# Clamping the variance on VectorE instead of ScalarE in a two-layer normalise-and-convolve kernel

## The chip, the cores and the metric

The kernel runs on one core of a Trainium2 chip. The metric is the device time of one execution in microseconds (us). A core has TensorE (PE, with its weight loads as PEld), VectorE (DVE), ScalarE (ACT), GpSimd (POOL) and SyncE (SP), which here issues the transfers. Each engine runs its own instructions in order, and they wait for each other through semaphores.

## What is computed

The input is x, 32 images of 384 channels of 56 x 56, in float32. Two layers, each a group normalisation (32 groups of 12 channels), a depthwise convolution, and an addition to what went in:

```python
def _gn(v, G=32, eps=1e-5):
    g = v.reshape(B_, G, C_ // G, H_, W_)
    m = jnp.mean(g, axis=(2, 3, 4), keepdims=True)
    s = jnp.var(g, axis=(2, 3, 4), keepdims=True)
    return ((g - m) / jnp.sqrt(s + eps)).reshape(v.shape)

# layer 0: global depthwise convolution over the rows, (56 x 1) taps, circular, with a position term and a bias
x = x + _L0_conv_ref(_gn(x), L0_conv_pe, L0_conv_weight, L0_conv_bias)
# layer 1: depthwise 3 x 3 convolution, padding 1
x = x + _L1_conv_ref(_gn(x), L1_conv_k)
```

## The kernel before

**Units.** The work is cut into 64 units: a group of 12 channels and half of the images (NB = 16). A unit's tile X[u % 6] is [128, 12, 16, 28] float32: the partitions hold the 56 image rows twice, once for the even and once for the odd columns, so that both convolutions become small matrix products over the rows. Six X tiles are in flight. Each normalised copy goes to one of three XN tiles.

**Phases and steps.** A phase v has 12 steps i = 0 to 11. In step n = 12 v + i TensorE does channel n of layer 0 (`layer0`, L410, into one of three banks conv0) and channel q = n - 30 of layer 1, in three parts: `centre(q)` (L377), which starts the sum in a bank of conv1, `neighbours(q - 1)` (L385) and `far_neighbours(q - 1)` (L393), which ends it. conv1 is two pairs of banks; a pair holds two channels. The program order within a step on TensorE is neighbours, centre, far neighbours, layer 0. L377 and L410 use one pair of array quadrants (rows and columns of the same half), L385 and L393 the other, so that the two streams run beside each other. In the text they are called the centre stream and the neighbour stream.

**VectorE.** It adds the finished banks back into X: `add_conv0` (L319) and, in every even step, `add_conv1` (L328), two channels at a time, which sets free the pair of conv1 banks that `centre` needs two steps later (semaphore x2_done). Between these it takes the layer-0 statistics of nine images a phase by BN_STATS (L275), sums the GAIN rows (L281), forms the variances (`variance`, L287 and L290 for layer 0 in step 3, L293 for layer 1 in step 9) and the reciprocals (`scale`, L301, in steps 4 and 10). VectorE's order within a phase is written out by hand in one loop. The L328 of step 4 stands right behind the layer-0 variance, the one of step 10 stands behind the layer-1 variance and one L319. They are called the early add and the late add.

**ScalarE.** It takes squares and sums of the other images by passes that accumulate (L535, L536 for layer 0, L539 for layer 1), in groups between which `squares` (L545), `mean` (L558, L561), `deviation` and `normalise` (L574, two images) stand. `deviation` is a Relu on the variance (L565), which guards the square root against a negative rounding error, and then the square root with eps as its bias (L567). L301 on VectorE waits for the latter.

**GpSimd** multiplies mean and scale into SHIFT (L659) and normalises 14 of the 16 images of a unit and layer, one TENSOR_SCALAR each (L663, 128x336). **SyncE** issues stores and loads of sixths of a unit: `store(u, p)` waits for the conv1 adds of that sixth (L192), and the load of the unit six later into a freed sixth stands behind it (L180). VectorE's first BN_STATS of a unit (step 3 of phase u - 2) waits until all six sixths have landed, and the layer-0 variance of that phase is behind it.

**Even and odd phases.** In even phases TensorE also does work for the next group's constant rows (L461, L464, L477), which goes on into step 0 of the odd phase behind.

```python
for v in PHASES:
    for i in range(CG):
        n = CG * v + i
        if i % 2 == 0:
            add_conv1((n - LAG) // 2 - 1)
        if i == 9 and exists(v - 1):
            variance(1, v - 1)
        if i % 3 != 1 and exists(v):
            add_conv0(n)
...
        if i == 3 and exists(v + 1):
            variance(0, v + 1)
```

Of the kernel before, what the change touches and what calls it, by code (L numbers as in the profile page):

```python
# [35 lines left out]
EARLY_SPLIT = {(0, 0): (6, 11), (0, 1): (6, 11)}  # L36
ACT_NORM = NB - 11
ADDS = 8

ONE = H  # L40
OUT = H + 1
# [6 lines left out]
ALU = mybir.AluOpType  # L48
ACT = mybir.ActivationFunctionType
# [7 lines left out]
def residual_convs(nc, x_h, w0_h, w1_h, marks_h, out_h):  # L57
    with ExitStack() as ctx:
        def sb(name, shape, dtype=F32):
            return ctx.enter_context(nc.sbuf_tensor(name, shape, dtype))  # L60
# [4 lines left out]
        def sem(name):  # L65
            return ctx.enter_context(nc.semaphore(name))
# [11 lines left out]
        VAR = [sb(f"VAR{l}", [128, NB]) for l in range(2)]  # L78
# [34 lines left out]
        var_ready = [sem(f"var{l}_ready") for l in range(2)]  # L113
        var_clamped = [sem(f"var{l}_clamped") for l in range(2)]
# [62 lines left out]
        def _(sp):  # L177
# [35 lines left out]
            def move_gain(u):  # L213
                sp.wait_ge(x1_done, ADDS * (u + 1))
                if u >= 1:
                    sp.wait_ge(gain_summed, u)
                sp.dma_start(GAIN[:].rearrange("c b v -> c (b v)"),
                             X[u % NX][ONE:SIDE + ONE + 1:SIDE].rearrange("p c b v -> p c (b v)")).then_inc(gain_moved, 16)
# [43 lines left out]
        def _(dve):  # L262
# [21 lines left out]
            def variance(l, u):  # L284
                dve.wait_ge(msq_ready[l], u + 1)
                if l == 0:
                    nc.vector.scalar_tensor_tensor(out=PSQ[:], in0=total0[:, :, 2], scalar=-1.0 / HALF, in1=MSQ[0][:],  # L287
                                                   op0=ALU.mult, op1=ALU.subtract).then_inc(part_ready, 1)
                    dve.wait_ge(part_ready, u + 1)
                    nc.vector.scalar_tensor_tensor(out=VAR[0][:], in0=total0[:, :, 0], scalar=-1.0 / HALF, in1=PSQ[:],  # L290
                                                   op0=ALU.mult, op1=ALU.add).then_inc(var_ready[0], 1)
                else:
                    nc.vector.scalar_tensor_tensor(out=VAR[1][:], in0=total1[:, :, 0], scalar=-1.0 / HALF, in1=MSQ[1][:],  # L293
                                                   op0=ALU.mult, op1=ALU.subtract).then_inc(var_ready[1], 1)

            def scale(l, u):
                dve.wait_ge(std_ready[l], u + 1)
                if u >= 2:
                    dve.wait_ge(xn_pool[l], u - 1)
                    dve.wait_ge(xn_act[l], u - 1)  # L300
                nc.vector.reciprocal(SCALE[l][u % 2][:], STD[l][:]).then_inc(scale_ready[l], 1)  # L301
# [34 lines left out]
# [9 lines that stand above are left out]
                    if i == 0 and exists(v + 1):  # L345
                        statistics(v + 1, 3)
                    if i == 7 and exists(v - 1):
                        sum_gain(v - 1)
                    if i == 3 and exists(v + 2):
                        statistics(v + 2, 0)  # L350
                    if i == 3 and exists(v + 1):
                        variance(0, v + 1)
                    if i == 4 and exists(v + 1):
                        scale(0, v + 1)
                        normalise_early(0, v + 1)
                    if i == 6 and exists(v + 2):
                        statistics(v + 2, 1)
                    if i == 8 and exists(v + 2):
                        statistics(v + 2, 2)
                    if i == 10 and exists(v - 1):  # L360
                        scale(1, v - 1)
                        normalise_early(1, v - 1)
# [149 lines left out]
        def _(act):  # L512
# [8 lines left out]
            def statistics(l, u, images):  # L521
                for b in images:
                    images_read[0] += 1
                    if b == 0:
                        if l == 0:
                            act.wait_ge(x_loaded[u % NX], 16 * PARTS * (u // NX + 1))
                        else:
                            act.wait_ge(x1_done, ADDS * (u + 1))
                        if u >= 2:
# [31 lines left out]
                nc.scalar.activation(MSQ[l][:], means[l], ACT.Square).then_inc(msq_ready[l], 1)  # L561

            def deviation(l, u):
                act.wait_ge(var_ready[l], u + 1)
                nc.scalar.activation(VAR[l][:], VAR[l][:], ACT.Relu).then_inc(var_clamped[l], 1)  # L565
                act.wait_ge(var_clamped[l], u + 1)
                nc.scalar.activation(STD[l][:], VAR[l][:], ACT.Sqrt, bias=TINY).then_inc(std_ready[l], 1)  # L567

# [38 lines left out]
            for v in PHASES:  # L607
# [4 lines left out]
                if v < EARLY and exists(v + 1):  # L612
                    squares(v + 1)
                    mean(0, v + 1)
                    deviation(0, v + 1)
                    normalise(0, v + 1)
# [10 lines left out]
                if v >= EARLY and exists(v + 1):  # L627
                    deviation(0, v + 1)
# [4 lines left out]
                if v < EARLY and exists(v - 1):  # L633
                    mean(1, v - 1)
                    deviation(1, v - 1)
# [96 lines left out]
```

## Time and profile before

| | before |
|---|---|
| median of 3 runs | 1303.46 us (1303.13 to 1307.39) |
| the profiled execution, its own time | 1307.42 us |
| its span | 1305.6 us |
| mean granted TensorE clock | 0.995 |
| busy: PE, PEld | 1261.4 us (97%), 751.3 us (58%) |
| busy: DVE, ACT, POOL | 1146.1 us (88%), 1142.8 us (88%), 1096.1 us (84%) |
| moved by the DMA queues | 402.74 MB, mean 308 GB/s |

The busy times are shares of one span and are not added up: all engines run beside each other. Matmuls are pipelined, so that a busy PE may still be waiting inside. A wait counts only where the engine that ends last has to take it, and so the rows below come mostly from the timeline of single phases.

### The profile page before, as it was taken

To read this page: it belongs to the slowest core of one execution; us is meant where nothing else is said; L and a number is where in the kernel's file an instruction comes from. 1 tells how busy PE (TensorE), PEld (TensorE's weight loads), DVE (VectorE), ACT (ScalarE), POOL (GpSimd) and SP (SyncE) were. 2 spreads that over 40 slices of the span, in tenths; PEclk is the share of its full clock that TensorE was granted. 3 is DMA by queue.
4 is the path that set the end of the run, shared out by engine and by line. 5 is a ranking of instruction groups with operands and counts; after the bars stand their busy time and mean duration, and the time that the engine had idled before them with its cause. 6 is when DMAs were issued, how large, how long until landed. Compare 5 with 4: busy or idle time off the path is not lost.

```text
span 1305.6 us, 42473 instructions
## 1 busy us (share of the span) xinstructions
PE 1261.4 (97%) x15104; PEld 751.3 (58%) x15104; DVE 1146.1 (88%) x1889; ACT 1142.8 (88%) x4676; POOL 1096.1 (84%) x1910
## 2 busy tenths in 40 slices
PE   3699999999999999999999999999999999999998
PEld 1245665655665565665565556556555656656665
DVE  6689998998998998999899999999999999989853
ACT  4589999999999999999999999999999999999740
POOL 1489889888988988988898898898889889889942
PEclk9899999999999999999999999999999999999999
DMA  9369999999999999999999999999999999998533
GB/s 370 143 217 326 322 318 324 335 338 318 327 318 327 334 333 323 329 322 328 324 327 334 328 332 318 333 316 339 337 331 325 317 334 327 329 328 315 190 144 156
DMA packets 123363, 402.74 MB, mean 308 GB/s; under 512 B 14992, under 2 KB 16656, under 8 KB 123152
## 3 DMA queue, kind: packets, MB, share of 16 engines
q1 hardware_dynamic: 123104, 400.02, 87.1%
q8 instruction: 120, 1.97, 0.6%
q14 instruction: 91, 0.75, 0.2%
q10 hardware_dynamic: 48, 0.01, 0.0%
HBM read 220.88 MB, written 176.16 MB: 304 GB/s over the span
## 4 chain that ended last, share of the span: by engine, by line
PE 88%; DMA 5%; DVE 4%; issue 1%; ACT 1%; SPq 1%; POOL 0%; DVEq 0%; POOLq 0%
PE conv L385 24%; PE conv L410 20%; PE conv L393 20%; PE conv L377 20%; DMA X<-x 4%; DVE ST L275 1%; DVE X L328 1%; DVE X L319 1%; PE sums L477 1%; DMA W<-w 1%; ACT SKIP L539 1%; SPq L180 0%; PE sums L427 0%; PE sums L445 0%; PE sums L425 0%
## 5 line engine op out<-in xcount | busy, mean ns | idle before, releaser
L663 POOL TENSOR_SCALAR XN<-X,NEG,SCALE 128x336 f32<-128x336 f32 x1776 | 1074.7, 634 | 69.1 <-PE conv L393 68.7
L385 PE MATMUL conv<-XN,W 64*56 64x448 f32 x3072 | 741.0, 540 | 0.0
L410 PE MATMUL conv<-XN,W 64*57 64x448 f32 x3072 | 727.9, 544 | 11.6 <-POOL XN L663 6.1
L377 PE MATMUL conv<-XN,W 64*56 64x448 f32 x3072 | 724.2, 540 | 2.5 <-DVE X L328 1.9
L393 PE MATMUL conv<-XN,W 64*56 64x432 f32 x3072 | 715.5, 527 | 0.0
L328 DVE TENSOR_TENSOR X<-conv,X 128x896 f32<-128x896 f32 x384 | 418.3, 1089 | 87.5 <-PE conv L393 81.1
L539 ACT ACTIVATE SKIP<-X 128x336 bf16<-128x336 f32 x1024 | 478.1, 470 | 0.0
L319 DVE TENSOR_TENSOR X<-conv,X 128x448 f32<-128x448 f32 (+1 forms) x512 | 429.6, 847 | 28.2 <-PE conv L410 21.1
L385 PEld LDWEIGHTS conv<-XN,W 64*56 64x56 f32 x3072 | 231.8, 127 | 115.2 <-issue 26.9
L393 PEld LDWEIGHTS conv<-XN,W 64*56 64x56 f32 x3072 | 233.1, 126 | 100.3 <-issue 25.3
L275 DVE BATCH_NORM_STATS2 ST<-X 128x6 f32<-128x336 f32 x593 | 265.9, 496 | 20.8 <-DMA X<-x 20.8
L410 PEld LDWEIGHTS conv<-XN,W 64*57 64x57 f32 x3072 | 211.5, 129 | 108.9 <-issue 74.6
L377 PEld LDWEIGHTS conv<-XN,W 64*56 64x56 f32 x3072 | 201.3, 126 | 81.9 <-issue 56.9
L535 ACT ACTIVATE SKIP<-X 128x336 bf16<-128x336 f32 x431 | 201.7, 468 | 4.3 <-DMA X<-x 4.3
L536 ACT ACTIVATE SKIP<-X 128x336 bf16<-128x336 f32 x431 | 201.6, 468 | 0.0
L539 ACT ACTIVATION_READ_ACCUMULATOR SKIP<-X 128x1 f32 x1024 | 194.1, 190 | 0.0
L574 ACT ACTIVATE XN<-X,SHIFT,SCALE 128x336 f32<-128x336 f32 x262 | 159.4, 658 | 9.5 <-POOL SHIFT L659 7.9
L659 POOL TENSOR_TENSOR SHIFT<-NEG,SCALE 128x2 f32<-128x2 f32 (+1 forms) x128 | 26.0, 203 | 115.6 <-DVE SCALE L301 106.1
L536 ACT ACTIVATION_READ_ACCUMULATOR SKIP<-X 128x1 f32 x431 | 80.7, 187 | 0.0
L535 ACT ACTIVATION_READ_ACCUMULATOR SKIP<-X 128x1 f32 x431 | 80.7, 187 | 0.0
L558 ACT ACTIVATE NEG<-sums 128x16 f32<-128x16 f32 x128 | 22.9, 179 | 42.4 <-PE sums L450 27.5
L545 ACT ACTIVATE ST<-ST 128x18 f32<-128x18 f32 (+1 forms) x64 | 15.0, 235 | 38.3 <-DVE ST L275 38.3
(44 smaller groups left out, 579.5 us busy)
## 6 DMA issues: line engine op xcount, KB each, us to landing
X<-x SPq DMA_DIRECT2D x384, 448.0 KB, 5.6
out<-X SPq DMA_DIRECT2D x384, 448.0 KB, 4.4
W<-w SPq DMA_DIRECT2D x32, 1008.0 KB, 8.8
W<-w SPq DMA_DIRECT2D x32, 354.0 KB, 6.7
GAIN<-X SPq DMA_DIRECT2D x64, 42.0 KB
W<-ROWS SPq DMA_DIRECT2D x124, 1.3 KB
MARKS<-marks SPq DMA_DIRECT2D x1, 86.0 KB, 2.0
W<-ROWS ACTq DMA_DIRECT2D x4, 1.3 KB
```

The costliest lines, as they stand in the source:

```text
L275: last = nc.vector.bn_stats(ST0[u % 2][:, b].rearrange("p a s -> p (a s)"), X[u % NX][:, :, b, :])
L319: nc.vector.tensor_tensor(x, conv0[:, n % 3 + 1 - channels:n % 3 + 1, 0:N], x, ALU.add).then_inc(x1_done, 1)
L328: nc.vector.tensor_tensor(x, conv1[pair % 2][:, :, 0:N], x, ALU.add).then_inc(x2_done, 1)
L377: nc.tensor.matmul(conv1[q // 2 % 2][LIVE[s], q % 2, 0:N], W1[u // 2 % 2][PART[s], c, 1, :], normalised(1, u)[PART[s], c].rearrange("p b v ...
L385: nc.tensor.matmul(conv1[q // 2 % 2][LIVE[s], q % 2, 0:N], W1[u // 2 % 2][PART[1 - s], c, 2 - 2 * s, :], normalised(1, u)[PART[1 - s], c]. ...
L393: nc.tensor.matmul(bank[:, :, 1 - s:V - s], W1[u // 2 % 2][PART[1 - s], c, 2 * s, :], normalised(1, u)[PART[1 - s], c, :, s:V - 1 + s], st ...
L410: nc.tensor.matmul(conv0[WIDE[s], n % 3, 0:N], W0[u // 2 % 2][PART[s], c, 1:OUT + 1], normalised(0, u)[PART[s], c].rearrange("p b v -> p ( ...
L535: nc.scalar.activation(skip(), x, ACT.Square, accum_out=st[:, b, 0, 0:1])
L536: nc.scalar.activation(skip(), x, ACT.Copy, scale=1.0 / HALF, accum_out=st[:, b, 0, 1:2]).then_inc(act_images, 1)
L539: nc.scalar.activation(skip(), x, ACT.Square, accum_out=ST1[u % 2][:, b:b + 1]).then_inc(act_images, 1)
L574: last = nc.scalar.activation(normalised(l, u)[:, :, b, :], X[u % NX][:, :, b, :], ACT.Identity, bias=SHIFT[l][u % 2][:, at:at + 1], scale ...
L663: last = nc.gpsimd.tensor_scalar(normalised(l, u)[:, :, b, :], X[u % NX][:, :, b, :], negative_mean(l, u)[:, b:b + 1], SCALE[l][u % 2][:, ...
```

## The change

`CLAMPED = (0, 1)` names the layers whose variance is now clamped on VectorE, by a scalar_tensor_tensor that takes the maximum of VAR and 0 and then of that and VAR once more; its input VAR and its output are 128x16 tiles in SBUF. It waits for the variance by the semaphore var_ready, as ScalarE did. ScalarE's Relu is left out for those layers; its square root waits for var_clamped, which VectorE now raises.

```diff
--- before.py
+++ after.py
@@ -36,6 +36,7 @@
 EARLY_SPLIT = {(0, 0): (6, 11), (0, 1): (6, 11)}
 ACT_NORM = NB - 11
 ADDS = 8
+CLAMPED = (0, 1)
 
 ONE = H
 OUT = H + 1
@@ -289,9 +290,18 @@
                     dve.wait_ge(part_ready, u + 1)
                     nc.vector.scalar_tensor_tensor(out=VAR[0][:], in0=total0[:, :, 0], scalar=-1.0 / HALF, in1=PSQ[:],
                                                    op0=ALU.mult, op1=ALU.add).then_inc(var_ready[0], 1)
+                    if 0 in CLAMPED:
+                        clamp(0, u)
                 else:
                     nc.vector.scalar_tensor_tensor(out=VAR[1][:], in0=total1[:, :, 0], scalar=-1.0 / HALF, in1=MSQ[1][:],
                                                    op0=ALU.mult, op1=ALU.subtract).then_inc(var_ready[1], 1)
+                    if 1 in CLAMPED:
+                        clamp(1, u)
+
+            def clamp(l, u):
+                dve.wait_ge(var_ready[l], u + 1)
+                nc.vector.scalar_tensor_tensor(out=VAR[l][:], in0=VAR[l][:], scalar=0.0, in1=VAR[l][:],
+                                               op0=ALU.max, op1=ALU.max).then_inc(var_clamped[l], 1)
 
             def scale(l, u):
                 dve.wait_ge(std_ready[l], u + 1)
@@ -561,8 +571,9 @@
                 nc.scalar.activation(MSQ[l][:], means[l], ACT.Square).then_inc(msq_ready[l], 1)
 
             def deviation(l, u):
-                act.wait_ge(var_ready[l], u + 1)
-                nc.scalar.activation(VAR[l][:], VAR[l][:], ACT.Relu).then_inc(var_clamped[l], 1)
+                if l not in CLAMPED:
+                    act.wait_ge(var_ready[l], u + 1)
+                    nc.scalar.activation(VAR[l][:], VAR[l][:], ACT.Relu).then_inc(var_clamped[l], 1)
                 act.wait_ge(var_clamped[l], u + 1)
                 nc.scalar.activation(STD[l][:], VAR[l][:], ACT.Sqrt, bias=TINY).then_inc(std_ready[l], 1)
```

On VectorE the clamp stands right behind each variance. For VectorE in one steady phase before (names with buffer numbers; X4 and X1 are tiles of units, conv1_0 and conv1_1 the two pairs of banks; the BN_STATS into ST0_1 is the one of step 3):

```order
L275 BN_STATS ST0_1<-X3 128x6
L287 SCALAR_TENSOR_TENSOR PSQ<-sums,MSQ0 128x16
L290 SCALAR_TENSOR_TENSOR VAR0<-sums,PSQ 128x16
L328 TENSOR_TENSOR X4<-conv1_0,X4 128x896
L301 RECIPROCAL SCALE0_0<-STD0 128x16
...
L275 BN_STATS ST0_1<-X3 128x6 x3
L293 SCALAR_TENSOR_TENSOR VAR1<-sums,MSQ1 128x16
L319 TENSOR_TENSOR X1<-conv0,X1 128x448
L328 TENSOR_TENSOR X5<-conv1_1,X5 128x896
L301 RECIPROCAL SCALE1_0<-STD1 128x16
```

and for VectorE in a steady phase of the changed kernel, whose line numbers are higher by one at L276 and by up to ten at L338:

```order
L276 BN_STATS ST0_1<-X1 128x6
L288 SCALAR_TENSOR_TENSOR PSQ<-sums,MSQ0 128x16
L291 SCALAR_TENSOR_TENSOR VAR0<-sums,PSQ 128x16
L303 SCALAR_TENSOR_TENSOR VAR0<-VAR0 128x16
L338 TENSOR_TENSOR X2<-conv1_0,X2 128x896
L311 RECIPROCAL SCALE0_0<-STD0 128x16
...
L276 BN_STATS ST0_1<-X1 128x6 x3
L296 SCALAR_TENSOR_TENSOR VAR1<-sums,MSQ1 128x16
L303 SCALAR_TENSOR_TENSOR VAR1<-VAR1 128x16
L329 TENSOR_TENSOR X5<-conv0,X5 128x448
L338 TENSOR_TENSOR X3<-conv1_1,X3 128x896
L311 RECIPROCAL SCALE1_0<-STD1 128x16
```

L303 is new twice a phase. The order of everything else on VectorE is as it was, and both adds L338 (L328 before) now stand behind a clamp.

For ScalarE in a steady phase before, from the layer-1 mean on:

```order
L558 ACTIVATE NEG_1<-sums 128x16
L561 ACTIVATE MSQ<-sums 128x16
L574 ACTIVATE XN<-X,SHIFT_1,SCALE_1 128x12x28 x2
L565 ACTIVATE VAR<-VAR 128x16
L567 ACTIVATE STD<-VAR,MARKS 128x16
```

and in the changed kernel:

```order
L568 ACTIVATE NEG_1<-sums 128x16
L571 ACTIVATE MSQ<-sums 128x16
L585 ACTIVATE XN<-X,SHIFT_1,SCALE_1 128x12x28 x2
L578 ACTIVATE STD<-VAR,MARKS 128x16
```

The Relu is gone, and nothing else has moved. TensorE, GpSimd and SyncE have the instructions that they had.

## Rows read from the trace of the kernel before

**Rows 1.** The page, busy time of each engine over the span

```profile
PE 1261.4 (97%) x15104; PEld 751.3 (58%) x15104; DVE 1146.1 (88%) x1889; ACT 1142.8 (88%) x4676; POOL 1096.1 (84%) x1910
PE 88%; DMA 5%; DVE 4%; issue 1%; ACT 1%; SPq 1%; POOL 0%; DVEq 0%; POOLq 0%
```

**Rows 2.** Groups by line: busy us, mean ns, idle before, releasers

```profile
L565 ACT ACTIVATE VAR<-VAR 128x16 f32<-128x16 f32 x128 | 26.4, 207 | 8.3 <-DVE VAR L290 6.2 <-DVE VAR L293 0.7
L545 ACT ACTIVATE ST<-ST 128x18 f32<-128x18 f32 (+1 forms) x64 | 15.0, 235 | 38.3 <-DVE ST L275 38.3
```

**Rows 3.** Waits from 200 to 1200 us: total us, times, longest

```profile
POOL XN L663 <- PE conv L393: 59.3, 52, 1.2
DVE ST L275 <- DMA X<-x: 10.8, 14, 1.3
```

**Rows 4.** Timeline of DVE, end of the odd phase that ends at 719.75

```profile
713.97 1.09 DVE L328 TENSOR_TENSOR X<-conv,X 128x896 f32<-128x896 f32 x1
717.21 0.15 DVE L293 SCALAR_TENSOR_TENSOR VAR<-sums,MSQ 128x16 f32<-128x16 f32 x1
717.29 0.61 DVE L319 TENSOR_TENSOR X<-conv,X 128x448 f32<-128x448 f32 x1
717.82 1.08 DVE L328 TENSOR_TENSOR X<-conv,X 128x896 f32<-128x896 f32 x1
```

**Rows 5.** Timeline of PEld, the same place

```profile
718.95 0.13 PEld L377 LDWEIGHTS conv<-XN,W 64*56 64x56 f32 x2 [0.29 <-DVE X L328]
```

**Rows 6.** Timelines of DVE, PEld and PE, end of the even phase before

```profile
698.67 1.08 DVE L328 TENSOR_TENSOR X<-conv,X 128x896 f32<-128x896 f32 x1
699.80 0.25 PEld L377 LDWEIGHTS conv<-XN,W 64*56 64x56 f32 x4
699.49 0.59 PE L410 MATMUL conv<-XN,W 64*57 64x448 f32 x2
699.87 0.59 PE L377 MATMUL conv<-XN,W 64*56 64x448 f32 x2
700.24 0.59 PE L377 MATMUL conv<-XN,W 64*56 64x448 f32 x2
700.71 0.59 PE L410 MATMUL conv<-XN,W 64*57 64x448 f32 x2
```

**Rows 7.** Timeline of DVE, steps 3 and 4: an odd, then an even phase

```profile
707.75 0.16 DVE L287 SCALAR_TENSOR_TENSOR PSQ<-sums,MSQ 128x16 f32<-128x16 f32 x1
707.94 0.17 DVE L290 SCALAR_TENSOR_TENSOR VAR<-sums,PSQ 128x16 f32<-128x16 f32 x1
708.06 1.09 DVE L328 TENSOR_TENSOR X<-conv,X 128x896 f32<-128x896 f32 x1
...
726.68 0.17 DVE L290 SCALAR_TENSOR_TENSOR VAR<-sums,PSQ 128x16 f32<-128x16 f32 x1
727.04 1.09 DVE L328 TENSOR_TENSOR X<-conv,X 128x896 f32<-128x896 f32 x1 [0.18 <-PE conv L393]
```

**Rows 8.** Chain that ended last, into an odd phase that waits for its load

```profile
620.82 1.09 DVE X L328
621.92 0.34 SPq L192
622.31 8.20 DMA X<-x
630.54 0.51 DVE ST L275
631.25 1.09 DVE X L328
632.48 0.58 PE conv L377 x2
```

**Rows 9.** Single lines: duration in ns, min/median/max

```profile
L308 DVE TENSOR_SCALAR XN<-X,NEG,SCALE x10: 448/599/752, 20.8 to 35.2; 128x336 f32<-128x336 f32 x10
L663 POOL TENSOR_SCALAR XN<-X,NEG,SCALE x1776: 616/632/918, 21.0 to 1280.7; 128x336 f32<-128x336 f32 x198
L275 DVE BATCH_NORM_STATS2 ST<-X x593: 479/495/513, 12.3 to 1220.8; 128x6 f32<-128x336 f32 x198
```

**Rows 10.** Timeline of POOL: beside L308 at the start, then steady

```profile
21.01 4.14 POOL L663 TENSOR_SCALAR XN<-X,NEG,SCALE 128x336 f32<-128x336 f32 x6
...
711.09 8.46 POOL L663 TENSOR_SCALAR XN<-X,NEG,SCALE 128x336 f32<-128x336 f32 x14 [1.19 <-PE conv L393]
```

## The prediction

> **What bounds the kernel now.** I begin with the busy times and the chain that ended last [rows 1]: TensorE is busy for 97% of the span and makes up 88% of the chain, while VectorE, ScalarE and GpSimd are busy for 84 to 88% each and hardly stand in the chain (VectorE 4%). So the matmuls bound the kernel, and an edit on another engine counts only at a place where TensorE waits for that engine. The totals of the waits then say whether the other engines have room. GpSimd's normalisations wait for TensorE to free their buffer, 52 times and 59.3 us between 200 and 1200 us [rows 3], so their scale comes early enough. ScalarE's L545 waits 38.3 us for VectorE's statistics [rows 2], so ScalarE is not late either. What is left is the hand-over of the conv1 banks from VectorE's add L328 to TensorE's centre L377, and for this I read the timelines of single phases.
>
> At the end of an odd phase VectorE starts its add at 713.97 and then has no gap up to the late add, which runs from 717.82 to 718.90 [rows 4]. TensorE's weight load for L377 stands at 718.95 after 0.29 us of waiting for L328 [rows 5]. It follows the end of the add by 0.05 us, so here VectorE sets TensorE's pace, with nothing to spare. At the end of an even phase the late add ends at 699.75 and the weight load follows at 699.80, again by 0.05. But its matmul stands at 699.87, because L410 from 699.49 holds those quadrants for 0.37 us (the distance of the two L377, 699.87 and 700.24), and the next L410 comes 0.47 after the second L377, not 0.37 [rows 6]. There TensorE has 0.07 + 0.10 = 0.17 us in hand. I count the steady part as 30 odd and 30 even phases; these two patterns recur in nearly all of them.
>
> In odd phases a transfer matters too. In the chain, a late add at 620.82 in an even phase is followed by the store at 621.92 and the load of X at 622.31, which takes 8.20 us and releases BN_STATS in step 3 of the odd phase, then the early add, then L377 [rows 8]. Such waits number 14 between 200 and 1200 us, 10.8 us in all [rows 3].
>
> **ScalarE's part.** It loses 128 Relus of 207 ns [rows 2], some 26 us of busy time. I cost this at nothing: ScalarE's next wait is for VectorE's statistics, and the reciprocals that it feeds end in a GpSimd that waits for TensorE [rows 2, 3]. Without that cover each Relu would be worth its 0.21 us.
>
> **What a clamp costs VectorE.** It depends on the instruction ahead of it and waits for its semaphore. The same pair exists: L287 starts at 707.75, the dependent L290 at 707.94, so 0.19 us from start to start [rows 7]. The clamp therefore adds 0.19 us, or 0.20 behind L290, which is 0.01 longer.
>
> To this comes a cost that has no row of its own. VectorE's L308 in the ramp is an elementwise operation all of whose operands lie in SBUF. It takes 448 ns at the least and 752 beside GpSimd's L663, which itself goes up to 918 from a median of 632 [rows 9]; six L663 then need 4.14 us, 0.69 each, against 8.46 for 14, 0.60 each, in a steady phase [rows 10]. So the two engines take turns there. BN_STATS with one SBUF input doesn't change beside GpSimd (479 to 513 ns [rows 9]), and all of VectorE's steady two-input operations read PSUM with one of them. The clamp reads SBUF twice, VAR and VAR, and stands where GpSimd is in its run of 14. The bounds of this wait are 0 (it behaves as BN_STATS) and 0.30 us (it behaves as L308, 752 - 448). I hold a wait likelier than none, since L308 is the nearest in kind, and take the middle, 0.15, because the clamp may arrive anywhere in an L663. So a clamp costs 0.34 us; nearly always, as GpSimd rests little.
>
> The Trainium skill's page "SBUF — State Buffer", section "Who interferes with whom", says that a VectorE instruction with two SBUF inputs contends with a GpSimd instruction that reads SBUF, and that the one that issues second is blocked until the other has finished. L308's and L663's stretched rows agree with such taking of turns; no row here shows an operation with two SBUF inputs. By that rule the sum is the one below, and without it the first rival.
>
> **The sum.**
> - Late add, odd phases: the clamp is in the run without a gap, and L377 has nothing to spare: 30 x 0.34 = 10.2 us (bounds 30 x 0.19 = 5.7 and 30 x 0.49 = 14.7).
> - Late add, even phases: 0.17 is hidden: 30 x (0.34 - 0.17) = 5.1 us (0.6 to 9.6).
> - Early add, even phases: L328 comes 0.36 after L290, having waited for TensorE, where 0.12 do in the odd one [rows 7]. With the clamp it needs 0.12 + 0.20 + 0.15 = 0.47, so 30 x 0.11 = 3.3 us (0 to 30 x 0.26 = 7.8).
> - Early add, odd phases: where no load is late, L377 moves by the clamp, but the neighbour stream does not, and from it VectorE's run of [rows 4] starts; the delay is swallowed by the wait of [rows 5]. Nothing, if that wait stays. In the 14 phases with a late load that reserve is used up. GpSimd is between two runs there, so 14 x 0.20 = 2.8 us.
> - The late load itself: the late add in the even phase moves by 0.34, TensorE only by 0.17, so the load comes 0.17 later against it: 14 x 0.17 = 2.4 us.
>
> The sum is 23.8 us, so the profiled execution, 1307.4 us, becomes 1331.2. That one stands 4.0 us above the median of 1303.46; the terms are the same for the other runs, apart from how many loads are late. Against the median I forecast 1303.5 + 23.8 = **1327.3 us**, with the bounds of the terms 1315.0 and 1340.8.
>
> **Rivals.**
> 1. *VectorE pays only for its own instruction.* No turn-taking with GpSimd. For it: the clamp has 16 elements a partition, and BN_STATS is untouched. The sum is 5.7 + 0.6 + 0 + 2.8 + 2.4 = 11.5 us, **1315.0 us**. Chance 0.30.
> 2. *The loads give it back.* A longer phase gives each load more time, and the 10.8 us of waits for them [rows 3] shrink. If all of it went, with the cheap clamp, then the time would be 1303.5 + 11.5 - 10.8 = **1304.2 us**, no change that can be told. Against it: the issue of the load hangs on the late add that the clamp delays. Chance 0.07.
> 3. *ScalarE was late after all.* Its place is L545, whose squares TensorE needs in step 3 for the layer-0 sums. If ScalarE and not VectorE's statistics decided when L545 starts, each Relu less would bring TensorE forward in both layers' work: 30 x 0.21 = 6.3 us for the odd phases alone, and with VectorE's delay hidden behind that, **1297.2 us**. It decides from the point where L545 no longer waits for L275; it waits 38.3 us before 64 of them, 0.6 each [rows 2], so this is unlikely. Chance 0.03.
>
> That the change doesn't do what it says is excluded by the order of instructions: both clamps stand ahead of both adds.
>
> **How the numbers follow.** The forecast has 0.60, the rivals 0.30, 0.07 and 0.03. A difference under 0.3% (3.9 us) is about what can't be told from no change. The first two cases lie above 1307.4, so slower has 0.90, no change 0.07, faster 0.03. The range runs from 1309, where part of the late loads gives back some of the cheap sum, up to 1340, where the clamp waits as long as L308 did. Both large cases lie in it, and what is left out is the third of the weak ones and the ends of the two, some 0.2.
>
> **What would show it.** In the profile after: L303 on VectorE 128 times, with a duration clearly above the 0.16 us of L287 if it takes turns with GpSimd, and like it if not; from the start of the layer-1 variance to the start of the late add 0.95 us in place of 0.61, or 0.80 by rival 1; the weight load of L377 still 0.05 us behind the late add in both kinds of phase; phases that are longer by 0.34 (odd) and 0.28 (even); ScalarE some 26 us less busy with the time in waits for L275. The forecast is wrong if the distance grows and the phases don't, which would mean that the weight load isn't released by that add, or if the waits for X shrink by more than 3 us.

## The result and the profile after

The changed kernel takes 1329.08 us (median of 5 runs, 1326.21 to 1329.76), where the kernel before takes 1304.09 (5 runs, 1303.13 to 1307.39). The ratio is 1.018, with a 95% interval of 1.0163 to 1.0197: slower by 25.0 us. The forecast was 1327.3 us. The profiled execution took 1329.45 us, its span 1327.6 us, 22.0 us more than the profiled execution before.

The groups by line of the kernel after (busy us, mean ns, idle before, releasers) have the new instruction, the root that waits for it, and the squares L555, which are L545 of [rows 2]:

```profile
L303 DVE SCALAR_TENSOR_TENSOR VAR<-VAR 128x16 f32<-128x16 f32 x128 | 48.0, 375 | 4.4
L578 ACT ACTIVATE STD<-VAR,MARKS 128x16 f32<-128x16 f32 x128 | 38.9, 304 | 16.8 <-DVE VAR L303 13.9
L555 ACT ACTIVATE ST<-ST 128x18 f32<-128x18 f32 (+1 forms) x64 | 14.9, 232 | 46.7 <-DVE ST L276 46.7
```

The line of the clamp alone (duration in ns, min/median/max):

```profile
L303 DVE SCALAR_TENSOR_TENSOR VAR<-VAR x128: 174/352/964, 20.0 to 1292.2; 128x16 f32<-128x16 f32 x128
```

The same instruction on the same 16 elements lasts 174 ns or five times as long. 128 x 0.174 would be 22.3 us; it is busy for 48.0, so 25.7 us of it are waiting, 0.20 us a clamp. ScalarE is busy for 1120.4 us, 22.4 less than before, and waits more for VectorE's statistics (46.7 us against 38.3): its lost Relus turned into idle time.

The timeline of VectorE at the end of an even phase of the kernel after, then that of GpSimd and of the weight loads at the same place:

```profile
629.26 0.16 DVE L296 SCALAR_TENSOR_TENSOR VAR<-sums,MSQ 128x16 f32<-128x16 f32 x1
629.45 0.35 DVE L303 SCALAR_TENSOR_TENSOR VAR<-VAR 128x16 f32<-128x16 f32 x1
629.72 0.61 DVE L329 TENSOR_TENSOR X<-conv,X 128x448 f32<-128x448 f32 x1
630.26 1.07 DVE L338 TENSOR_TENSOR X<-conv,X 128x896 f32<-128x896 f32 x1
```

```profile
623.14 8.44 POOL L674 TENSOR_SCALAR XN<-X,NEG,SCALE 128x336 f32<-128x336 f32 x14 [1.31 <-PE conv L403]
```

```profile
631.39 0.18 PEld L387 LDWEIGHTS conv<-XN,W 64*56 64x56 f32 x4 [0.20 <-DVE X L338]
```

The clamp starts 0.19 us after the variance, as L290 did after L287 [rows 7]. It lies in GpSimd's run of 14 and takes 0.35. From the variance to the late add it is now 1.00 us (629.26 to 630.26), where it was 0.61 (717.21 to 717.82 in [rows 4]). The add ends at 631.33, and the weight load for the centre follows at 631.39, by 0.06 us. It now shows a wait of 0.20 for the add in an even phase as well, where [rows 6] show none.

A long case, steps 3 and 4 of another even phase, VectorE and then GpSimd:

```profile
659.00 0.17 DVE L291 SCALAR_TENSOR_TENSOR VAR<-sums,PSQ 128x16 f32<-128x16 f32 x1
659.21 0.96 DVE L303 SCALAR_TENSOR_TENSOR VAR<-VAR 128x16 f32<-128x16 f32 x1
660.09 1.08 DVE L338 TENSOR_TENSOR X<-conv,X 128x896 f32<-128x896 f32 x1
```

```profile
651.70 8.45 POOL L674 TENSOR_SCALAR XN<-X,NEG,SCALE 128x336 f32<-128x336 f32 x14
661.47 0.20 POOL L670 TENSOR_TENSOR SHIFT<-NEG,SCALE 128x2 f32<-128x2 f32 x1 [1.33 <-DVE SCALE L311]
```

The clamp ends at 660.17, within 0.02 us of the end of GpSimd's run (651.70 + 8.45 = 660.15): it waited not for one L674 but for the last two. The early add starts 1.09 us after the variance and not 0.36 [rows 7].

An odd phase, the same place, VectorE and then GpSimd:

```profile
718.55 0.17 DVE L291 SCALAR_TENSOR_TENSOR VAR<-sums,PSQ 128x16 f32<-128x16 f32 x1
718.76 0.63 DVE L303 SCALAR_TENSOR_TENSOR VAR<-VAR 128x16 f32<-128x16 f32 x1
719.31 1.08 DVE L338 TENSOR_TENSOR X<-conv,X 128x896 f32<-128x896 f32 x1
```

```profile
710.91 8.45 POOL L674 TENSOR_SCALAR XN<-X,NEG,SCALE 128x336 f32<-128x336 f32 x14 [0.19 <-PE conv L420]
```

The clamp ends at 719.39, GpSimd's run at 719.36. The same holds for all clamps that are longer than 0.18 us, 96 of the 128: each begins while an L674 runs and ends 0.02 to 0.03 us after the end of an L674, in 82 cases of the one that was running and in 14 of the next. The other 32 last 174 to 177 ns; they begin 0.48 us or more into an L674, or when none runs.

The phases themselves, measured from the first layer-0 matmul of one to that of the next, over 29 even and 30 odd steady phases of each profiled execution:

```
                      even: median   mean   odd: median   mean   sum of all 59
before                      19.09   19.10         19.07  19.31          1133.2
after                       19.36   19.47         19.56  19.71          1155.7
```

The steady phases account for 22.5 us, the whole difference of the two executions: 10.7 us in the even ones and 11.8 in the odd ones. The waits between 200 and 1200 us, as in [rows 3], have one surprise:

```profile
POOL XN L674 <- PE conv L403: 56.6, 51, 1.4
DVE ST L276 <- DMA X<-x: 2.7, 4, 1.0
```

VectorE waits 2.7 us for loads, in 4 places, where it was 10.8 us in 14.

### The profile page after: what moved, and what is told of

Same layout as the page of the kernel before. It is cut to its first block, busy times and chain, and to the rows that moved or that the text cites. A ratio compares the mean times of both kernels' runs of the same rounds, so it can differ in the third digit from the quotient of the medians.

```text
span 1327.6 us, 42473 instructions
## 1 busy us (share of the span) xinstructions
PE 1283.5 (97%) x15104; PEld 749.1 (56%) x15104; DVE 1185.6 (89%) x2017; ACT 1120.4 (84%) x4548; POOL 1096.5 (83%) x1910
## 4 chain that ended last, share of the span: by engine, by line
PE 91%; DVE 3%; DMA 3%; issue 1%; SPq 1%; ACT 1%; POOL 0%; DVEq 0%; POOLq 0%
PE conv L395 24%; PE conv L387 23%; PE conv L420 22%; PE conv L403 20%; DMA X<-x 2%; DVE X L329 1%; PE sums L487 1%; DVE ST L276 1%; DVE X L338 1%; SPq L181 1%; DMA W<-w 1%; ACT SKIP L549 1%; PE sums L437 0%; PE sums L455 0%; PE sums L435 0%
## 5 line engine op out<-in xcount | busy, mean ns | idle before, releaser
L674 POOL TENSOR_SCALAR XN<-X,NEG,SCALE 128x336 f32<-128x336 f32 x1776 | 1072.2, 622 | 69.6 <-PE conv L403 68.1
L338 DVE TENSOR_TENSOR X<-conv,X 128x896 f32<-128x896 f32 x384 | 417.6, 1087 | 85.7 <-PE conv L403 78.3
L420 PEld LDWEIGHTS conv<-XN,W 64*57 64x57 f32 x3072 | 216.7, 129 | 143.6 <-issue 95.9
L395 PEld LDWEIGHTS conv<-XN,W 64*56 64x56 f32 x3072 | 225.5, 126 | 101.2 <-issue 23.5
L403 PEld LDWEIGHTS conv<-XN,W 64*56 64x56 f32 x3072 | 228.6, 126 | 86.3 <-issue 16.4
L276 DVE BATCH_NORM_STATS2 ST<-X 128x6 f32<-128x336 f32 x593 | 265.8, 497 | 12.3 <-DMA X<-x 12.0
L387 PEld LDWEIGHTS conv<-XN,W 64*56 64x56 f32 x3072 | 202.8, 126 | 102.9 <-issue 61.7
L545 ACT ACTIVATE SKIP<-X 128x336 bf16<-128x336 f32 x431 | 202.5, 470 | 4.6 <-DMA X<-x 4.6
L545 ACT ACTIVATION_READ_ACCUMULATOR SKIP<-X 128x1 f32 x431 | 81.6, 189 | 0.0
L555 ACT ACTIVATE ST<-ST 128x18 f32<-128x18 f32 (+1 forms) x64 | 14.9, 232 | 46.7 <-DVE ST L276 46.7
```

What stands on the lines that cost most here:

```text
L276: last = nc.vector.bn_stats(ST0[u % 2][:, b].rearrange("p a s -> p (a s)"), X[u % NX][:, :, b, :])
L338: nc.vector.tensor_tensor(x, conv1[pair % 2][:, :, 0:N], x, ALU.add).then_inc(x2_done, 1)
L387: nc.tensor.matmul(conv1[q // 2 % 2][LIVE[s], q % 2, 0:N], W1[u // 2 % 2][PART[s], c, 1, :], normalised(1, u)[PART[s], c].rearrange("p b v ...
L395: nc.tensor.matmul(conv1[q // 2 % 2][LIVE[s], q % 2, 0:N], W1[u // 2 % 2][PART[1 - s], c, 2 - 2 * s, :], normalised(1, u)[PART[1 - s], c]. ...
L403: nc.tensor.matmul(bank[:, :, 1 - s:V - s], W1[u // 2 % 2][PART[1 - s], c, 2 * s, :], normalised(1, u)[PART[1 - s], c, :, s:V - 1 + s], st ...
L420: nc.tensor.matmul(conv0[WIDE[s], n % 3, 0:N], W0[u // 2 % 2][PART[s], c, 1:OUT + 1], normalised(0, u)[PART[s], c].rearrange("p b v -> p ( ...
```

## The experiments

Each time is a median against the kernel before on the same chip. The changed kernel itself is the point of reference for all of them.

### Is it the second input in SBUF?

**e1_one_input.** The clamp becomes a maximum over pairs whose second member is a constant 0, so it reads SBUF once. The variance is written beside these zeros, into VARZ, which is cleared once at the start (not shown); the clamp also waits until the root of the unit before has been taken.

```diff
-                nc.vector.scalar_tensor_tensor(out=VAR[l][:], in0=VAR[l][:], scalar=0.0, in1=VAR[l][:],
-                                               op0=ALU.max, op1=ALU.max).then_inc(var_clamped[l], 1)
+                if u >= 1:
+                    dve.wait_ge(std_ready[l], u)
+                nc.vector.tensor_reduce(out=VAR[l][:], in_=VARZ[l][:], axis=mybir.AxisListType.X, op=ALU.max
+                                        ).then_inc(var_clamped[l], 1)
```

> The clamp as a tensor_reduce (maximum) over pairs of (variance, 0): one SBUF input of 16 pairs where the changed kernel's clamp reads VAR twice; same places, same semaphores. Theory (the clamp takes turns with GpSimd because it has two SBUF inputs): it lasts about 0.2 us each time, whatever GpSimd does, and the time is that of the sum without the wait, 1304.1 + 11.5 = 1315.6 us, 1312 to 1319. Rival (a dependent instruction ahead of both adds costs this much whatever it reads, by its own pipeline or by GpSimd's load on SBUF): 1326 to 1330 us, with durations that vary as the changed kernel's 174 to 964 ns do.

Measured: 1312.76 us, ratio 1.0068 (1.0052 to 1.0085), 9.5 us above the 1303.24 of before on that chip. Its group by line:

```profile
L306 DVE TENSOR_REDUCE VAR<-VARZ 128x16 f32<-128x32 f32 x128 | 23.8, 186 | 4.6 <-DVE VARZ L292 0.3
```

All 128 last 185 to 189 ns, inside GpSimd's runs and outside. More than half of the change's cost is gone.

**e6_psum_input.** This keeps the kind of instruction and moves one of its inputs to PSUM, to columns that hold zeros; its second operation becomes an addition. The semaphore var_ready is now raised by the clamp, so that TensorE waits for it too.

```diff
-                nc.vector.scalar_tensor_tensor(out=VAR[l][:], in0=VAR[l][:], scalar=0.0, in1=VAR[l][:],
-                                               op0=ALU.max, op1=ALU.max).then_inc(var_clamped[l], 1)
+                nc.vector.scalar_tensor_tensor(out=VAR[l][:], in0=VAR[l][:], scalar=0.0, in1=sums[:, COLS_END:COLS_END + NB],
+                                               op0=ALU.max, op1=ALU.add).then_inc(var_ready[l], 1)
```

> Both layers clamped on VectorE in the places of the changed kernel, by the same kind of instruction, but its second input is a stretch of zeros in PSUM: max(VAR, 0) + 0. The only difference to the changed kernel in what is read is that one of the two inputs no longer lies in SBUF; TensorE and ScalarE now wait for the clamp itself. Theory (two SBUF inputs make it take turns with GpSimd): every clamp lasts 0.16 to 0.18 us, and the time is that of the one-input clamp, 1312.8, within 3 us. Rival (it is the kind of instruction, a scalar_tensor_tensor beside GpSimd): durations up to 0.96 us and 1327 us.

Measured: 1314.59 us, ratio 1.007 (1.0058 to 1.0082). The group and the line's durations:

```profile
L303 DVE SCALAR_TENSOR_TENSOR VAR<-VAR,sums 128x16 f32<-128x16 f32 x128 | 21.8, 171 | 4.4
L303 DVE SCALAR_TENSOR_TENSOR VAR<-VAR,sums x128: 170/170/172, 19.8 to 1278.8; 128x16 f32<-128x16 f32 x128
```

The rival is out. A scalar_tensor_tensor in the same place lasts 170 to 172 ns when one input lies in PSUM, and 174 to 964 when both lie in SBUF. The late add starts 0.81 us after the variance in the median, where it was 0.60 before and is 1.00 in the changed kernel. The Trainium skill, "SBUF — State Buffer", section "Who interferes with whom", says that a VectorE instruction with two SBUF inputs contends with a GpSimd instruction that reads SBUF, and the pair e6 and changed kernel agree. Its word that the one that issues second is blocked until the first finishes fits the 82 clamps that ended with the L674 that was running; the 14 others, such as the one of 0.96 us above, saw one L674 more go by.

### Which clamp costs what?

**e2_layer0** and **e3_layer1** clamp one layer on VectorE and leave the other with ScalarE's Relu.

```diff
-CLAMPED = (0, 1)
+CLAMPED = (0,)
```

> Only layer 0's variance is clamped on VectorE, ahead of the early add; layer 1 keeps ScalarE's Relu. Theory by places: early adds alone, 2.8 + 3.3 = 6.1 us, so 1310 us, up to 1313 if the waits for GpSimd are as long as in the changed kernel (mean 0.46 us per clamp). Rival (each clamp costs its time on VectorE wherever it stands): half of the 25 us, 1316.5 us.

```diff
-CLAMPED = (0, 1)
+CLAMPED = (1,)
```

> Only layer 1's variance is clamped on VectorE, ahead of the late add; layer 0 keeps ScalarE's Relu. Theory by places: 10.2 + 5.1 for the late adds and 2.4 for the loads behind them, 17.7 us, so 1322 us, 1318 to 1324. Rival (each clamp costs its time wherever it stands): 1316.5 us. If the two clamps only cost together (one eats the other's reserve), the two single ones sum to clearly less than 25 us.

Measured: layer 0 alone 1315.65 us, ratio 1.0093 (1.0076 to 1.0111), 12.4 us; layer 1 alone 1321.98 us, ratio 1.014 (1.0123 to 1.0158), 18.7 us. Their clamps, first of e2, then of e3:

```profile
L303 DVE SCALAR_TENSOR_TENSOR VAR<-VAR 128x16 f32<-128x16 f32 x64 | 33.2, 519 | 2.2
```

```profile
L303 DVE SCALAR_TENSOR_TENSOR VAR<-VAR 128x16 f32<-128x16 f32 x64 | 24.1, 376 | 2.2
```

The late clamp costs more, as expected, and about what was expected (17.7 us). The early one was expected at 6 us, 9 at the most, and costs 12.4: a miss. The row of e2 has the reason: its clamps last 519 ns in the mean, 345 more than the bare 174, more than twice the 0.15 us that the sum allowed for. Set against the starts of GpSimd's L674 (the same line in this kernel), 15 of its 64 clamps begin 0.01 to 0.03 us after one, and last 0.62, and 22 begin 0.24 or 0.25 us after one, and last 0.64; in the changed kernel 54 of the 128 begin 0.28 to 0.31 us after one and last 0.35, and 20 that begin 0.50 after one last 0.174. The two single costs also sum to 31.1 us, more than the 25 of both together; the expectation had spoken of less. What I can show is that the waits differ from kernel to kernel: a mean of 519 ns here for layer 0 against 448 in the changed kernel, and of 376 in e3 for layer 1 against 301. A shift of VectorE or GpSimd by a tenth of a microsecond moves the clamp to another part of an L674. How much of the 6 us this makes up was not separated.

### Is it the place ahead of the add?

**e5_behind_add.** Layer 0 alone, by the two-input instruction, behind the early add.

```diff
-                    if 0 in CLAMPED:
-                        clamp(0, u)
...
                     if i == 4 and exists(v + 1):
+                        clamp(0, v + 1)
                         scale(0, v + 1)
```

> Layer 0 alone is clamped on VectorE, by the same two-input instruction, but behind the early add instead of ahead of it. Theory by places: the clamp is as long as before (it still meets GpSimd), but the add that TensorE waits for is not behind it; ScalarE's root waits about 1 us longer, for which GpSimd has 1.2 us in hand. 1304 to 1307 us, where the clamp ahead of the add gave 1315.7. Rival (the clamp hurts by what it does to GpSimd or by VectorE's load, not by its place): 1312 us or more.

Measured: 1302.73 us, ratio 0.999 (0.9979 to 1.0), no change that can be told, against 1315.65 with the clamp ahead of the add. But one half of what I expected missed:

```profile
L301 DVE SCALAR_TENSOR_TENSOR VAR<-VAR 128x16 f32<-128x16 f32 x64 | 12.0, 187 | 0.1
```

Behind the add, the clamp nearly always begins in the gap between GpSimd's two runs or in the last 0.14 us of the first, and lasts 187 ns in the mean. The move took away the wait for GpSimd and the place at once, so this run shows that layer 0's clamp can be free on VectorE, and not which of the two would have been enough.

**e9_late_behind.** Layer 1 alone, behind the late add.

```diff
-                    if 1 in CLAMPED:
-                        clamp(1, u)
...
                     if i == 10 and exists(v - 1):
+                        clamp(1, v - 1)
                         scale(1, v - 1)
```

> Layer 1 alone is clamped on VectorE, by the two-input instruction, but behind the late add. Theory by places: TensorE's centre no longer waits for the clamp, which cost 18.7 us ahead of the add (1322.0); ScalarE's root then waits some 1.3 us a phase, about what it idles (1.2), so 1304 to 1308 us. Rival (ScalarE's groups become late, since its root of layer 1 stands in the middle of them): 1315 us or more.

Measured: 1320.11 us, ratio 1.0118 (1.0102 to 1.0134): the rival's side. Its waits between 200 and 1200 us:

```profile
ACT STD L577 <- DVE VAR L301: 78.1, 51, 2.1
PEld sums L434 <- ACT SKIP L548: 44.0, 52, 1.5
```

ScalarE's root now waits 1.5 us in every phase, the passes behind it run late, and TensorE waits for them before its sums in step 3. In the starts of the matmuls the cost has moved: the step from layer 0's channel 11 to the next phase's 0 is 1.60 us (even) and 1.99 (odd), as in the kernel before in phases that wait for no load, and the one from channel 2 to 3 has grown from 1.69 to 1.89 and 2.01. So the late add was rid of the clamp's cost, and ScalarE paid instead. ScalarE's 1.2 us of idle time a phase was no reserve for a wait of 1.5 in one place.

**e12_twice.** The one-input kernel, with the layer-1 clamp done twice in a row.

```diff
+                if l == 1:
+                    nc.vector.tensor_reduce(out=TWICE[:], in_=VARZ[l][:], axis=mybir.AxisListType.X, op=ALU.max
+                                            ).then_inc(clamped_twice, 1)
+                    dve.wait_ge(clamped_twice, u + 1)
```

> The one-input kernel (1312.8), whose layer-1 clamp is done twice, the first time into a tile that nothing reads, the second waiting for the first: 0.19 + 0.02 = 0.21 us more on VectorE ahead of each late add, and nothing else. Theory (with the first clamp the reserve of both kinds of phase is used up, so the late add hands every further delay to TensorE): 59 x 0.21 = 12.4 us more, 1325 us, 1322 to 1327. Rival (the loads of X or GpSimd set part of the pace, and swallow some): 1319 us or less.

Measured: 1324.35 us, ratio 1.0154 (1.0132 to 1.0176), 11.6 us above the one-input kernel, where 12.4 were expected. The phases have medians of 19.41 (even) and 19.42 us (odd), where the one-input kernel has 19.19 and 19.21. Each phase is longer by 0.22 and 0.21, which is the added 0.21: once the reserve is gone, the late add hands over the whole delay.

**e8_eight_one_input** and **e7_eight** move one BN_STATS of the late run to ScalarE, with the one-input clamps and with the Relus.

```diff
-ACT_STATS = 7
+ACT_STATS = 8
...
-                for b in range(first + n * STAT_PARTS[part] // 9, first + n * STAT_PARTS[part + 1] // 9):
+                parts = (0, 1, 3, 5, 8) if n == 8 else [n * p // 9 for p in STAT_PARTS]
+                for b in range(first + parts[part], first + parts[part + 1]):
```

> The same move of one image to ScalarE, with both clamps on VectorE in the one-input form. The late run on VectorE is 0.41 us shorter and 0.19 longer than before. Theory: what the clamp cost at the late add is gone, 1299 to 1304 us, against 1312.8 for the one-input clamp alone; and ScalarE, without its Relus, has 0.4 us a phase more room than in the run with the Relus kept. Rival (the late add is not what the clamp delays): 1310 us or more.

> The kernel before, but one image of layer-0 statistics per unit moves from VectorE (a BN_STATS of 0.41 us ahead of the late add) to ScalarE (two passes, 0.93 us). Theory (VectorE's run up to the late add sets TensorE's pace in odd phases): that add comes 0.41 us earlier and TensorE gains what it waited for, up to 0.15 us a phase until GpSimd's normalisation is next, so 1298 to 1302 us, if ScalarE has the room (it idles 63 us between 200 and 1200 us, 1.2 us a phase). Rival (ScalarE becomes late with it): over 1308 us.

Measured: 1304.65 us (ratio 1.0001, 0.999 to 1.0011) with the clamps and 1304.09 (0.9992, 0.9982 to 1.0002) with the Relus. With VectorE's late run shorter by one BN_STATS the clamps cost nothing, as they should. But the gain that I expected of e7 did not come: odd phases fell to a median of 18.97 us, even ones rose to 19.22, with 1.55 us from channel 0 to 1 and 1.65 from 5 to 6, where they had 1.50 and 1.57. The late add was therefore not the only thing that sets the pace of the kernel before. What the even phases gained in length was not followed up.

### ScalarE's part, and the loads

**e4_no_clamp** leaves the Relu out and puts nothing in its place; a variance that rounding made negative would not be caught.

```diff
-                nc.scalar.activation(VAR[l][:], VAR[l][:], ACT.Relu).then_inc(var_clamped[l], 1)
-                act.wait_ge(var_clamped[l], u + 1)
```

> No clamp on any engine: ScalarE's Relu is left out and nothing stands in its place, so a variance that rounding made negative would not be caught. Theory (ScalarE's Relu lies beside other work): 1304 us within 2 us, with ScalarE some 26 us less busy. Rival (a lighter ScalarE brings TensorE forward): 1297 us or less.

Measured: 1303.51 us, ratio 1.0 (0.9987 to 1.0012). No cost of the Relus can be told from nothing; they lay beside other work.

**e10_before_lag1** and **e11_after_lag1** were to take the late loads away from both kernels.

```diff
-RELOAD_LAG = 2
+RELOAD_LAG = 1
```

> The kernel before, with each load of X issued one store earlier (RELOAD_LAG 1 instead of 2). Theory (the kernel before loses about 8 us to loads that land late in odd phases, and the changed kernel hardly any, so that part of the clamp's cost is given back there): the waits for X fall from 10.8 us to under 3 and the time to 1296 to 1300 us. Rival (SyncE, which then waits for the store to land before it can issue the next one, delays stores and loads as much as it gains): 1303 us or more, with the waits for X as before.

> The changed kernel with the same earlier loads. Theory (its waits for X are only 2.7 us): 1325 to 1329 us, so that the change costs 28 to 32 us between the two kernels with early loads, against 25 with the loads as they are. Rival (the loads play no part in the difference): the two kernels with early loads stand 25 us apart as well.

Measured: 1412.11 us (ratio 1.0821, 1.0798 to 1.0845) and 1407.27 (1.0795, 1.077 to 1.0821). Both expectations fell. The waits of SyncE's queue and then of TensorE's loads in e10, between 200 and 1200 us:

```profile
SPq L180 <- DMA out<-X: 558.4, 259, 6.3
...
PEld sums L461 <- DMA W<-w: 72.7, 23, 5.0
PE sums L461 <- DMA W<-w: 54.5, 20, 4.2
```

SyncE stands 558 us waiting for stores to land, and the weights, which it issues too, come late. The changed kernel is no slower than the other here. These two runs say nothing on what late loads of X are worth to the change, which stays open.

## Why the prediction came out as it did

- **What bounds the kernel**: held. The 22.5 us stand in the lengths of TensorE's phases, and the weight load of L377 still follows the add by 0.05 to 0.06 us.
- **ScalarE at nothing**: held (e4: 0.3 us, inside the interval).
- **The clamp's own 0.19 us**: held. At 629.45 it starts 0.19 after the variance, and where no wait is added the late add moves by 0.21 (e6) or 0.23 us (e1). These two kernels cost 9.6 and 9.5 us, against the 11.5 of rival 1.
- **Turn-taking with GpSimd**: the mechanism held; e6 shows it, and so do the ends of the 96 long clamps. Its size was not one number. The mean is 0.20 us and not 0.15, and the bound of 0.30 is not a bound: single clamps waited 0.79 us. The bound came from L308, which is stretched by 0.30; a clamp can wait for the rest of an L674 and for the next one as well.
- **Early and late add, even phases**: together 0.27 us (19.09 to 19.36) in 22 of 29 phases, where the sum has 0.28, and this agreement is in part luck. The early add gave 0.12 and the late one 0.15, against 0.11 and 0.17. But in the medians the late add moved by 0.40 (0.60 to 1.00) and not by 0.34. Of this 0.12 was hidden because the early clamp had held up TensorE by as much, which the sum did not see, and 0.13 by the reserve. The reserve alone shows in e1, where the early clamp costs even phases nothing: the late add moves by 0.23 and the step over the phase's end grows by 0.10, so 0.13 was in hand and not 0.17. In e3 the add moves by 0.44 and the step grows by 0.31. In 6 of the 29 phases the early clamp lasted 0.96, and the phase grew by 0.72; e2 has the early clamp at its worst and costs twice the sum's term.
- **Late add, odd phases**: of the right size in few phases. In 6 of 30 the early clamp lasted about 0.21 and the late one 0.35, and the phase went from 19.04 to 19.36, 0.32, where the sum has 0.34. In the others one clamp or both had another length, and the median odd phase is 19.56.
- **Early add, odd phases**: this step failed. The sum gives it nothing where no load is late, and 0.20 us in the other phases, with GpSimd between two runs. But the undisturbed odd phases have this clamp inside GpSimd's run, as at 718.76; in the kernel before, too, that run (from 700.52, 8.48 us long) went on past the variance of 707.94. In 26 of 30 odd phases the clamp lasts over 0.18 us, in 17 of them 0.39 to 0.83, and that is more than the reserve swallows. In 11 phases with a clamp of 0.40 to 0.82 the step from channel 5 to 6 is 2.18 to 2.29 us, where 1.57 is the undisturbed value; the late clamp then lasts only 0.17, the late step is 1.85 instead of 1.99, and the phase takes 19.52 to 19.56. Another 4 phases, where the late clamp has 0.39 as well, take 20.1.
- **The late loads**: failed. The sum adds 2.8 and 2.4 us for phases with a late load, and the waits for loads fell from 10.8 to 2.7 us instead. A fall by more than 3 us is what the prediction itself named as a sign that it is wrong, and for this step it is. Part of the fall is chance: in three kernels whose total time is that of before, the waits are 6.6 us (e4), 3.1 (e5) and 1.7 (e7). The load's issue does hang on the late add, but the waits vary from kernel to kernel by more than the 2.4 us that I charged. That the longer phases also gave the loads time, as rival 2 has it, is possible and not shown.

So the total, 23.8 us forecast and 25.0 measured, has the mechanism right and its number by luck. The profiled executions say where: the even phases took 10.7 us more, where the sum has 8.4, the odd ones 11.8 more, where it has 15.4. In the odd ones the early clamps cost what the sum had left out, and the waits for loads shrank where it had let them grow.

## What to carry to other kernels

Here a short instruction was priced by its place and its operands, not by its elements: look for what it delays on its own engine (here the add that frees a bank), and for whether it reads SBUF twice beside a busy GpSimd. If such an operation must stay, one input in PSUM or a one-input form took 25 us down to under 10 here, and for layer 0 a place behind the add, at the end of GpSimd's run or in the gap behind it, took 12 us down to nothing. An average of idle time on an engine (1.2 us a phase on ScalarE) doesn't cover a single wait of 1.5 us in front of work that another engine needs.

## What was not expected of the hardware

VectorE's scalar_tensor_tensor on two 128x16 inputs in SBUF took up to 0.96 us beside GpSimd's TENSOR_SCALAR stream of 0.60 us each; at 659.21 it ended with the stream itself, two instructions on, while at 629.45 it got in behind the one that was running. What decides between one turn and two was not found: in the changed kernel clamps that began 0.29 us into an L674 lasted 0.35 in 54 cases and 0.96 in 6, and the 0.64 of those at 0.25 in e2 fits neither one turn nor two. GpSimd did not get slower by it: its 1776 normalisations have a mean of 622 ns after the change and of 634 before.
